# Transformer of four layers: a ternary feed-forward reordered, the next attention's first batches projected in its last steps, loops unrolled

### What is the reference?

```python
x = x + _L0_ffn_ref(_layernorm(x), w_gate, w_up, w_down)          # ternary weights, 8-bit activations, inner width 512
x = x + _L1_xattn_ref(_layernorm(x), ctx, ctx, wq, bq, wk, bk, wv, bv, wo, bo)   # 16 heads of 8

def _L0_ffn_ref(x, w_gate, w_up, w_down):
    gate = silu(_bitlinear(x, w_gate)); up = _bitlinear(x, w_up)
    return _bitlinear(gate * up, w_down)       # _bitlinear: act_quant(x) (scaled by the row's max), weight_quant(w)
```

### Which lines change?

GpSimd's step in the feed-forward is reordered, a wait for `xn` is put in front, and the first query split of the next attention moves into it. VectorE takes the moments and the norm of attention batches 0 and 1 one place earlier. TensorE turns and projects these batches in step 7 of the feed-forward, into the score banks `S_BANK[0]`, `S_BANK[1]` and `S_BANK[2]`, and ScalarE evacuates them there. The helper `batches` is gone: all its stages are unrolled (`straight`), and two loops of GpSimd as well.

```diff
-        def batches(eng, step, lead, lag, own=None, marks=0, first=0):
-            middle = (B - lead - lag) // 2
...
-            with eng.Fori(0, middle) as it:
...
@@ GpSimd, bitffn
                 def step(b, p, has):
+                    if has(-1):
+                        if has(1):
+                            pool.wait_ge(s["xn"], of(ph, "xn", b + 1))
+                        split_keys(1, b - 1, 1 - p)
                     if has(2):
                         scale_of(ph, b + 2, p)
-                    if has(0) and not has(1):
+                    if has(1) and not has(2):
                         for k in range(LAG):
                             scale_of("attn1", k, k)
-                    if has(-1):
-                        split_keys(1, b - 1, 1 - p)
+                    if has(0) and not has(1):
+                        split("attn1", 0, 0)
...
-                batches(pool, step, 2, 2)
+                straight(step, 2, 2)
@@ TensorE
+            def turn_first(b):
+                pe.wait_ge(s["xn"], of("attn1", "xn", b))
+                if b:
+                    pe.wait_ge(s["xnT"], of("attn1", "xnT", b - 1))
+                else:
+                    pe.wait_ge(s["h0"], of("bit0", "h0", B - 2))
+                pe.transpose(S_BANK[0][:, 0:P], xn[:, b, :], ident[:, :]).then_inc(s["xnT_ps"], 1)
+
+            def project_first(b):
+                pe.wait_ge(s["h0"], of("bit0", "h0", B - 2 + b))
+                project_queries("attn1", b, b, S_BANK[1 + b])
...
                         bit_inner(ph, b + 1, 1 - p)
+                    if has(0) and not has(1):
+                        turn_first(0)
+                        project_first(0)
+                        turn_first(1)
                     if has(0):
                         pe.wait_ge(s["h"], of(ph, "h", b))
...
                         project_keys(1, b, A_BANK)
+                    if has(0) and not has(1):
+                        pe.wait_ge(s["xnT"], of("attn1", "xnT", 1))
+                        project_first(1)
+                        scores("attn1", 0, 0, 0)
@@ ScalarE, bitffn
                     else:
+                        if has(0):
+                            copy_input("attn1", 0, 0, S_BANK[0][:, 0:P])
                         place(0, 2)
+                        if has(0):
+                            copy_queries("attn1", 0, 0, S_BANK[1])
+                            copy_input("attn1", 1, 1, S_BANK[0][:, 0:P])
                     if has(0):
...
                         evacuate_keys(1, b, p, A_BANK)
+                    if has(0) and not has(1):
+                        copy_queries("attn1", 1, 1, S_BANK[2])
                     place(2, GH)
@@ VectorE, bitffn
                     if has(0) and not has(1):
                         for k in range(LAG):
-                            moments("attn1", k, k, (s["x"], of(ph, "x", k)))
+                            scaled("attn1", k, k).then_inc(s["xn"], 1)
...
                         moments(ph, b + 2, p, (s["x"], of(before, "x", b + 2)))
+                    if has(1) and not has(2):
+                        for k in range(LAG):
+                            moments("attn1", k, k, (s["x"], of(ph, "x", k)))
...
-                    if has(0) and not has(1):
-                        for k in range(LAG):
-                            scaled("attn1", k, k).then_inc(s["xn"], 1)
@@ GpSimd, elsewhere
-            with pool.Fori(0, B // 2) as it:
-                for u in range(2):
-                    split_keys(3, it * 2 + u, u)
+            for b in range(B):
+                split_keys(3, b, b % 2)
```

More of the change, by code:

```diff
@@ L357, in hold @@
                 eng.sem_inc(held, 1)
-        def batches(eng, step, lead, lag, own=None, marks=0, first=0):
-            middle = (B - lead - lag) // 2
-            for b in range(first, lag):
-                step(b, b % 2, lambda k: 0 <= b + k < B)
-            with eng.Fori(0, middle) as it:
-                if own:
-                    own.turn(it, marks)
-                for u in range(2):
[L371 to L375, removed]
         def straight(step, lead, lag, first=0):
@@ L678, in attention @@
                         scale_of(ph, b, b)
-                split(ph, 0, 0)
+                if not scaled:
+                    split(ph, 0, 0)
                 bring_values(ph, 0, 0)
@@ L688, in attention @@
                         pool.tensor_tensor(part, k_raw[rows, b % 2, :, :], part, ALU.subtract).then_inc(k0_lower, 1)
-                batches(pool, step, LAG, LAG)
+                straight(step, LAG, LAG)
             attention("attn0")
@@ L701, in _ @@
             pool.wait_ge(k_placed, 16 * PLACES * 2 + 1)
-            with pool.Fori(0, B // 2) as it:
-                for u in range(2):
-                    split_keys(3, it * 2 + u, u)
+            for b in range(B):
+                split_keys(3, b, b % 2)
             attention("attn3")
-            with pool.Fori(0, B // U) as it:
-                for u in range(U):
-                    scale_of("moe3", it * U + u, u % 2)
+            for b in range(B):
+                scale_of("moe3", b, b % 2)
         @block.tensor
@@ L749, in turn_input @@
                 pe.wait_ge(s["xn"], of(ph, "xn", b))
-                if next_keys and not (isinstance(b, int) and b < 3):
+                if next_keys:
                     pe.wait_ge(k_evac, b + (2 * B - 2))
@@ L755, in turn_input, with project_queries @@
                 pe.transpose(A_BANK[:, 0:P], xn[:, p, :], ident[:, :]).then_inc(s["xnT_ps"], 1)
-            def project_queries(ph, b, p):
+            def project_queries(ph, b, p, to=A_BANK):
                 layer = LAYER.get(ph)
@@ L761, in project_queries @@
                     w = id_rep[:, g, :, :] if layer is None else wq_rep[:, layer, g, :, :]
-                    ins = pe.matmul(A_BANK[:, P * g:P * (g + 1)], w.rearrange("p a f -> p (a f)"),
+                    ins = pe.matmul(to[:, P * g:P * (g + 1)], w.rearrange("p a f -> p (a f)"),
                                     xnT[:, p, :], start=True, stop=True)
@@ L776, in scores @@
                           start=True, stop=True).then_inc(s["s_ps"], 1)
+            def turn_first(b):
[8 more added lines that the diff above has]
+                project_queries("attn1", b, b, S_BANK[1 + b])
             def begin_attention(ph, part):
                 if part == 0:
-                    if ph == "attn1":
-                        pe.wait_ge(k_evac, 2 * B)
                     turn_input(ph, 0, 0)
@@ L954, in attention @@
                         begin_attention(ph, part)
-                batches(pe, step, LAG, LAG)
+                straight(step, LAG, LAG)
             def experts_and_attention(mo, at):
@@ L1109, in step @@
                         project_keys(1, b, A_BANK)
+                    if has(0) and not has(1):
+                        pe.wait_ge(s["xnT"], of("attn1", "xnT", 1))
+                        project_first(1)
+                        scores("attn1", 0, 0, 0)
                 pe.wait_ge(v_ready, 2)
                 pe.wait_ge(s["x"], of("attn0", "x", B - 1))
-                batches(pe, step, 2, 2)
+                straight(step, 2, 2)
             def moe(ph):
@@ L1156, in moe @@
                 pe.wait_ge(ld_moe3, 32 * E)
-                batches(pe, step, 1, 1)
+                straight(step, 1, 1)
             def choose_tokens(ph):
@@ L1327, in _ @@
             bitffn("bit0")
-            attention("attn1", next_keys=True)
+            attention("attn1", next_keys=True, begun=True)
             experts_and_attention("moe1", "attn2")
@@ L1376, in evacuate_keys, with copy_input, copy_queries @@
                     ins.then_inc(k_evac, 1)
-            def copy_input(ph, b, p):
+            def copy_input(ph, b, p, at=A_BANK[:, 0:P]):
                 act.wait_ge(s["xnT_ps"], of(ph, "xnT_ps", b))
-                act.copy(xnT[:, p, :], A_BANK[:, 0:P]).then_inc(s["xnT"], 1)
-            def copy_queries(ph, b, p):
+                act.copy(xnT[:, p, :], at).then_inc(s["xnT"], 1)
+            def copy_queries(ph, b, p, at=A_BANK):
                 layer = LAYER.get(ph)
@@ L1387, in copy_queries @@
                 if layer is None:
-                    act.copy(qb[:, :], A_BANK[:, :]).then_inc(s["qb"], 1)
+                    act.copy(qb[:, :], at[:, :]).then_inc(s["qb"], 1)
                 else:
                     for g in range(NG):
-                        ins = act.activation(qb[:, P * g:P * (g + 1)], A_BANK[:, P * g:P * (g + 1)], ACT.Identity,
+                        ins = act.activation(qb[:, P * g:P * (g + 1)], at[:, P * g:P * (g + 1)], ACT.Identity,
                                              bias=bq_rep[:, layer, g:g + 1])
@@ L1484, in attention @@
                     begin_attention(ph)
-                batches(act, step, LAG, LAG)
+                straight(step, LAG, LAG)
             def experts_and_attention(mo, at):
@@ L1591, in step @@
                         evacuate_keys(1, b, p, A_BANK)
```

(12 more changed lines are left out.)

### What does the profiler show before the change?

How to read it: one execution, slowest core, us unless ns; L and a number is a source line. 1 busy time by engine, 2 the same in 40 slices (tenths; PEclk the granted TensorE clock), 3 DMA queues, 4 the chain that set the end, 5 groups by cost and what they waited for, 6 DMA issues and landing times.

```text
span 849.2 us, 17581 instructions
## 1 busy us (share of the span) xinstructions
PE 651.2 (77%) x5192; PEld 543.3 (64%) x5192; DVE 601.4 (71%) x2610; ACT 552.3 (65%) x1240; POOL 344.7 (41%) x412
## 2 busy tenths in 40 slices
PE   5368866569988967777777653574998889999998
PEld 5345644447758956666656532364987566899998
DVE  1988889647873599999999999677305677433332
ACT  2756846768964578788878732131436978878775
POOL 5524224545641476777777764434003232000000
PEclk9669975569999999999999955565999899999999
DMA  5260000000022000000000020000033000000000
GB/s 131 19 180 19 0 1 1 0 1 1 1 43 58 1 2 2 2 2 1 2 2 1 18 73 11 0 1 2 1 91 108 2 1 1 2 8 3 6 3 8
DMA packets 33032, 17.16 MB, mean 20 GB/s; under 512 B 11781, under 2 KB 29757, under 8 KB 32957
## 3 DMA queue, kind: packets, MB, share of 16 engines
q1 hardware_dynamic: 32957, 16.26, 7.8%
HBM read 13.63 MB, written 0.52 MB: 17 GB/s over the span
## 4 chain that ended last, share of the span: by engine, by line
DVE 44%; PE 35%; ACT 8%; issue 6%; POOL 5%; SPq 1%; DVEq 0%; DMA 0%; ACTq 0%; POOLq 0%
DVE sb_shared L2053 16%; DVE sb_v L2044 12%; PE bank L1136 7%; PE bank L1144 7%; PE bank L1221 2%; PE bank L854 2%; ACT sb_k_st L1349 2%; POOL sb_q_st L568 2%; PE bank L762 2%; PE bank L774 2%; PE bank L865 2%; DVE sb_k_st L2298 2%; DVE sb_p_sb L1918 2%; POOL sb_q_st L565 1%; PE bank L965 1%
## 5 line engine op out<-in xcount | busy, mean ns | idle before, releaser
L2053 DVE MATCH_REPLACE8 sb_shared<-sb_v,sb_shared 128x128 f32<-128x128 f32 x512 | 136.3, 284 | 0.0
L2044 DVE MAX8 sb_v<-sb_shared 128x8 f32<-128x128 f32 x512 | 111.4, 284 | 2.9 <-ACT sb_shared L1516 0.2
L540 POOL TENSOR_TENSOR sb_rstd<-sb_ve,sb_minus_half 128x1 f32<-128x1 f32 x48 | 26.5, 553 | 207.7 <-DVE sb_ve L1743 195.5
L994 PE MATMUL bank<-sb_w,sb_hT 128*128 128x128 f32 x512 | 70.3, 281 | 30.5 <-ACT sb_id_rep L1525 30.5
L1609 ACT ACTIVATE sb_k_part<-bank,sb_b_col 128x128 f32<-128x128 f32 x256 | 70.8, 387 | 26.2 <-PE bank L1136 26.0
L994 PEld LDWEIGHTS bank<-sb_w,sb_hT 128*128 128x128 f32 x512 | 63.5, 194 | 34.9 <-ACT sb_hT L1494 34.4
L1910 DVE TENSOR_REDUCE sb_mx<-bank 128x4 f32<-128x512 f32 x96 | 65.5, 682 | 14.9 <-PE bank L774 14.6
L965 PE MATMUL bank<-sb_ctx_tok,sb_w 128*128 128x128 f32 x512 | 71.2, 284 | 1.7 <-DVE sb_x_res L1955 1.7
L2149 DVE SCALAR_TENSOR_TENSOR sb_x_res<-bank,sb_gates,sb_x_res 128x128 f32 (+1 forms) x64 | 22.5, 351 | 68.9 <-PE bank L1144 68.8
L1136 PE MATMUL bank<-sb_xnT,sb_w 128*128 128x128 f32 x512 | 68.9, 278 | 0.0
L1918 DVE TENSOR_TENSOR sb_p_sb<-bank,sb_mx 128x512 f32<-128x512 f32 x96 | 65.8, 686 | 3.9
(11 more groups left out here) (304 smaller groups left out, 1604.8 us busy)
## 6 DMA issues: line engine op xcount, KB each, us to landing
sb_w<-in_L_ffn_w SPq DMA_DIRECT2D x16, 256.0 KB, 5.5
sb_w<-in_L_ffn_W SPq DMA_DIRECT2D x16, 256.0 KB, 5.0
sb_k_st<-sb_k_part SPq DMA_DIRECT2D x32, 64.0 KB
sb_w<-in_L_ffn_W_down SPq DMA_DIRECT2D x2, 456.0 KB
sb_w<-in_L_ffn_W_up SPq DMA_DIRECT2D x1, 682.0 KB
sb_ctx_tok<-in_ctx SPq DMA_DIRECT2D x1, 512.0 KB, 4.1
sb_x_res<-in_x SPq DMA_DIRECT2D x1, 512.0 KB, 5.4
out<-sb_x_res SPq DMA_DIRECT2D x8, 64.0 KB, 1.5
```

Of the source, the lines that this page charges most:

```text
L994: ins = pe.matmul(Y_BANK[1][:, 0:D], hT[:, e % 2, c, :], w2[:, e, c, :], start=(c == 0), stop=(c == NC - 1))
L2044: found[j] = own.mark(dve.max(v8[:, r, j, rnd, :], src[:, r, j, :]))
L2053: taken[j] = own.mark(dve.match_replace(sel[:, r, j, :], v8[:, r, j, rnd, :], src[:, r, j, :], TAKEN))
```

### How fast was the old version?

| what | value |
|---|---|
| median of three runs | 852.16 us |
| profiled execution: its own time, its span | 850.91 us, 849.2 us |
| granted TensorE clock, mean of the span | 0.873 |
| VectorE busy | 601.4 us (71%) |
| TensorE busy, weight loads | 651.2 us (77%), 543.3 us (64%) |
| ScalarE busy, GpSimd busy | 552.3 us (65%), 344.7 us (41%) |
| instructions | 17581 |

### What was expected?

No engine was taken as full in the feed-forward; a ring through TensorE, ScalarE, GpSimd and VectorE's stretched row set its step. 1.6 + 2.4 + 3.0 = 7.0 us off 852.2 gave 845.2 us, between 839.5 and 850.5.

### Did it help?

The edit saved 1.5% of the run time.

The changed kernel takes 839.35 us (median of four runs, 838.23 to 841.05) against 852.68 us of the kernel before beside it: 13.3 us less, a ratio of 0.9846 with a 95% interval of 0.9826 to 0.9866 (by the ratio, 13.1 us).

What follows compares the result with a forecast made beforehand.

Steps and rivals of the forecast that it cites:

- Twelve attention steps at 0.2 us each: Unrolled attention steps: fewer semaphore increments and register waits on their chains, taken between nothing and 0.4 us each, 2.4 us.
- Nothing was put down for stages without changed code: The sum held only feed-forward steps, attention steps and the change of stage; no term for other stages.
- The early projection at the change of stage: Projecting both batches during the last feed-forward steps takes transposes, projections and evacuations out of the fill: 3 us back.
- No gain from splitting ahead of the norm: GpSimd's feed-forward order: the split already waits for ScalarE's evacuation, so it should not start earlier; expected nothing.
- Four feed-forward steps at 0.4 us: Ternary feed-forward: a looped step takes 6.87 us, an unrolled one 6.47 us; four steps unrolled give 1.6 us.
- Nothing in the last experts: Last expert stage, also unrolled: full on TensorE, so no gain was taken there.

### Why the gain was right in direction and half in size

**The main cause is the unrolling**, with half to three quarters of a gain that was forecast as 7.0 us and measured as 13.3 (13.1 by the ratio). Done alone on the kernel before, it takes 6.6 us off (ratio 0.9923, 0.9889 to 0.9957); undone on the changed kernel everywhere but in the feed-forward, it gives 10.1 of the 13.1 us back (ratio 0.9965 instead of 0.9846). A looped step spends register operations, an extra semaphore increment at each wait and, at the turn of the loop, the branch between operations that wait for one another. In the fourth attention GpSimd began its query split 0.35 us behind ScalarE's evacuation in each looped step and 0.08 us unrolled. The norm's power began 0.41 us behind the split where the loop turns, 0.24 us where it is entered, and 0.07 or 0.08 us in the other two looped steps and unrolled; VectorE's norm waits at the end of that row. From these gaps (four times 0.27, and 0.33 and 0.16) an estimate is 1.6 us for the stage. With GpSimd's loops alone put back the second and the fourth attention grew by 1.6 and 1.1 us, and the kernel lost 3.7 us against the changed one (ratio 0.9889) and 5.7 us against the kernel beside it that has the key split's loop alone. The rest of the 10.1 us goes with the loops of TensorE, ScalarE and VectorE, which were not separated. The Trainium skill (Runtime: NRT & Kernel Launch, Instruction fetch mechanics) says that a taken branch to code outside the fetched window stalls the engine, one reason to unroll. The trace shows no such stall in the fourth attention: behind the branch at 691.94 us, which is taken, GpSimd's next operation began 0.17 us later, and 0.13 us behind the one at 709.17 us, which ends the loop.

**Twelve attention steps at 0.2 us each, 2.4 us: this is one of the two steps of the prediction that failed.** It was set halfway between nothing and the 0.4 us of a feed-forward step. The second and the fourth attention alone, eight looped steps, got 2.3 and 2.2 us shorter in the profiles, nearly 0.6 us a step; the first attention got 0.5 us or less. That this is more than scatter shows in the fourth attention, which took 61.74 to 61.79 us in four kernels that have it unrolled and 63.98 and 64.22 us in the two that loop in it on every engine. The feed-forward's price was no upper bound: with GpSimd's loops alone the two attentions took 67.40 and 62.88 us, with the loops of the other engines as well 68.14 and 64.22 us, against 65.82 and 61.74 us with neither (the kernel with the key split's loop alone). In the second attention the granted clock was 0.92 in all three, so there the difference is the loops'.

**Nothing was put down for stages without changed code, and they gave 3.7 us: this is the other step that failed.** Between the second and fourth attention the step order is the same before and after, and only the key split's loop is unrolled, yet the stretch shrank from 406.95 to 403.21 us. What changed there goes with TensorE's clock: two windows around the same matrix products that add the chosen experts' results back, first before, then after (columns: window, length, busy time and count of TensorE, its weight loads, VectorE, ScalarE and GpSimd, granted clock, DMA share, GB/s).

```profile
632.80:636.50 3.70, 3.64 (x18) 3.67 (x19) 0.00 (x0) 0.00 (x0) 0.00 (x0) 0.54 1.03 280
```

```profile
624.00:626.50 2.50, 2.50 (x22) 2.50 (x23) 0.43 (x2) 0.00 (x0) 0.00 (x0) 1.00 1.14 308
```

At a granted clock of 0.54 and 1.00 (near 1.2 and at 2.4 GHz) the same 128-wide products were recorded with 0.42 and 0.28 us; here 1.6 us came from it, and about 2 us from the transposes ahead of the token rounds and from the gathers. A loop on GpSimd's key split is not what holds the clock down at these products: with that loop alone put back, the piece from the token rounds to the fourth attention stayed at 87.8 us instead of 90.5, and the kernel took 837.48 us (ratio 0.9822). With all of GpSimd's loops put back the half clock lasted 6.1 us into the gathers instead of 3.0, and that piece took 89.6 us. With the loops of every engine put back outside the feed-forward the half clock was back at the products, and the whole stretch took 407.1 us. Why it falls there was not found.

**The sum of the parts leaves a rest.** Unrolling alone is 6.6 us, the feed-forward with its early projection 3.0 us, together 9.6 of 13.1, with the feed-forward's own unrolling in both. Mean granted clocks, medians of the runs, are 0.874 for either part alone and 0.887 for the whole change; the kernel before had 0.872 in 14 runs. Among these 14, spans of 846.0 to 846.8 us had 0.879 and the longest, 853.7 and 853.8 us, 0.870. The rest therefore goes together with less half-clock time. Which is cause and which is effect isn't settled.

**The early projection at the change of stage, forecast at 3 us, was about right with its costs.** From the last quantized batch to the first score maximum the kernel needs 6.77 us instead of 10.72, a gain of 3.9 us. The two moments moved into a busy step and batch 7 held behind the first projection made the last two batches 0.9 us longer, 12.19 instead of 11.31. With all loops outside the feed-forward put back, the first maximum still came at 170.36 us and the kernel gained 3.0 us (0.9 to 5.0), the feed-forward's own shorter steps among them.

**No gain from splitting ahead of the norm was right.** The split starts when ScalarE has evacuated the keys, in either order. With the old order, the norm's power ahead of the split, put back into the changed kernel the ratio is 0.9847 against 0.9846, and a step takes 6.47 us instead of 6.49. The power behind the split only makes VectorE wait 0.43 us, which it loses beside the split in the old order: there the row that scales ahead of the rounding takes 0.99 us, in the new order 0.49. The rounding row takes 1.38 us where it meets the split and 0.43 us where it doesn't, and ends 0.3 us behind it. The Trainium skill (SBUF — State Buffer, SBUF: two separate sides) describes the port pair that these two engines share as an exclusive lock that an operation of GpSimd, or one of certain kinds of VectorE, holds for a whole instruction; the row's end behind the split agrees.

**Four feed-forward steps at 0.4 us, 1.6 us, were near.** The step went from 6.87 to 6.49 us, and from batch 0 to batch 5 the stage got 1.2 us shorter. **Nothing in the last experts was right:** 133.99 and 134.02 us.

### What carries over to other kernels?

Where a small step passes from engine to engine, look at the gap between the releaser's end and the start of the next operation on each engine that runs in a hardware loop, and look at every step of a turn: here 0.35 us ahead of the query split in each looped step, 0.41 us ahead of the power only at the turn, against 0.08 us unrolled. The sum of these gaps along the ring is a first estimate of what unrolling that engine is worth (1.6 us for the fourth attention, where GpSimd's loops cost 1.1). A stage that is full on one engine gained nothing from it here: the last experts took 133.99 us before and 134.02 after. When steps before a stage get shorter, read the granted clock there in both traces before giving its gain to the code.

### What did the runs show of the hardware?

The same kernel's span scattered from 846.0 to 853.8 us over 14 runs on one chip, and the mean granted clock of a run went loosely with it (0.879 at the short end, 0.870 at the long, the lowest, 0.866, at 851.2). A difference of 3 us between two kernels' single profiles can thus be the scatter of one kernel. The place at which TensorE fell to half clock moved even in stages with the same code: before, it stood at half clock from 633.0 to 636.4 us between two busy stretches, and in the changed kernel it stayed at full clock through the same products.
